# Stacked context rows, and one stationary tile for both parts of the last keys' probabilities

## The chip, the cores and the metric

The kernel runs on one core of one Trainium2 chip. The metric is the device time of one execution in microseconds. Three runs of the kernel before gave 2991.22, 2992.26 and 2995.03 us; their median is 2992.26 us. A separate execution was profiled.

## The reference

A gated cross-attention layer is followed by a gated mixture-of-experts layer. x is 4 x 2048 x 512, the context is 4 x 154 x 384, all in float32:

```
q = layernorm(x) @ Wq;  k = context @ Wk;  v = context @ Wv      # 16 heads of 64
attn = softmax(q k^T / 8);  out = (attn v) @ Wo + bo
x = x + tanh(g_xattn) * out
logits = layernorm(x) @ router_w;  each token goes to one of 8 experts (capacity 1024)
x = x + tanh(g_ffn) * gate * (gelu(token @ w1[e]) @ w2[e])
```

The change touches the computation of v from the context and the product of the attention probabilities with v.

## The kernel before

**High and low parts.** TensorE multiplies in the format fp32r, which holds fewer bits than float32. Each operand is therefore kept as two parts: the high part is a copy by ScalarE into fp32r, the low part is what remains, computed by VectorE as a subtraction. A product is then three matmuls: low x high, high x low, high x high (`PASSES`, `split_matmul`, whose matmul is line 32). The product of the two low parts is left out.

**Keys.** The context has 154 rows per batch. The first 128 form one tile. The other 26 are called the last keys. Four heads form a quad. For a quad the last keys of its four heads are placed one above the other, 32 rows each, in one tile of 128 rows.

**Setup block** (lines 104 to 380, to about 82 us). The weights are loaded in ten pieces: pieces 0 to 3 are `wk`, 4 and 5 `wv`, 6 and 7 `wq`, 8 and 9 `wo`. They go through two buffers called `raw`. ScalarE makes the high part of a piece (line 266), VectorE the low part (line 296), and SP loads piece n+2 once piece n is split (line 176). The tuple `ORDER` fixes in which order SP, ScalarE and VectorE take these steps ("W") and those of the keys ("K", one per quad) and values ("V", one per batch). TensorE follows the same order through its semaphores. For each batch it computes four banks of v, each by nine matmuls of 128x512: for both halves of the heads, once from the first 128 context rows and once from `ctx_last`. `ctx_last` holds the 26 last rows of a batch four times over (24 copies by VectorE, line 318), since the four heads of a quad stand one above the other. ScalarE and VectorE move a bank into `stage`; a bank of the last keys takes four instructions of 32x128 on each of them, one for each head position (lines 280 and 309). SP writes `stage` to DRAM (line 201). The block ends when all stores have landed and the first `xT` is ready.

**Attention block** (lines 383 to 1218). A group is 512 tokens in four tiles of 128; there are 16 groups. A group has 16 units: unit u is quad u // 4 and tile u % 4. Each engine runs a list of steps written out by hand for a unit, and semaphores tie the lists together. Four units (a quad) are called a round here. In a round TensorE computes:

- at its first unit, `attend` for the quad before (line 632): two banks, each nine matmuls of 128x512, three for each of two heads and three for the last keys of the pair, whose moving operand is `probsT[:, s, 4, :]`;
- at its first unit, before `attend`, the transposes of the probabilities; the fifth, of the last keys (line 630), goes into the bank `LAST`, and at the first tile of a quad it waits until VectorE has read this bank for the quad before (semaphore `last_lo`);
- the queries of the next quad (two times twelve matmuls). The first of them write the bank of `attend`'s first half, and so wait for the low part of `attnT` (semaphore `attn_lo`);
- four times `project` and `scores`.

At the fourth unit of a round VectorE runs: low part of the probabilities, reciprocal, `add_projection` of tile 2, `row_max`, for unit 11 a low part of `xT`, then `last_part` (line 947), `add_projection` of tile 3 (line 959) and for unit 11 another low part of `xT`. At the next unit follow `row_max` (line 931) and the low parts of `attnT` (line 913). ScalarE runs its `last_part` (line 839) between two `exp` steps (line 824). At the next unit it runs first `exp` and then the high parts of `attnT` (line 808). Two more steps of TensorE bear on the round ends: `route` (line 680), which for unit 8 waits for `add_projection` of tile 3, and the transposes of the next `x` at unit 12, with waits for `xT`.

SP loads the values of a quad from DRAM by six DMAs (lines 513 and 517): at the start for all quads, and later at each change of batch.

**Expert block.** It follows the attention and is not touched.

Of the kernel before, what the change touches and what calls it, by code (L numbers as in the profile page):

```python
# [5 lines left out]
F32 = mybir.dt.float32  # L6
# [7 lines left out]
P = 128  # L14
# [27 lines left out]
def flamingo_block(nc, x, ctx_in, g_xattn, g_ffn, Wq, Wk, Wv, Wo, bo, router_w, w1, w2, out):  # L42
# [20 lines left out]
    VN = 2 * 4 * DH + 2 * DH  # L63
# [10 lines left out]
    values_dram = nc.dram_tensor("values_dram", (B, QUADS, P, VN), F32, kind="Internal").ap()  # L74
    x1_dram = nc.dram_tensor("x1_dram", (T + 1, D), F32, kind="Internal").ap()
# [29 lines left out]
def setup_block(nc, stack, sb, env):  # L105
# [5 lines left out]
    (RT, RL, ROWS, REM, PAIR, KN, VN) = [env[k] for k in ("RT", "RL", "ROWS", "REM", "PAIR", "KN", "VN")]  # L111
    ctx_in, keys_dram, values_dram, x1_dram, slots_dram = [env[k] for k in (
        "ctx_in", "keys_dram", "values_dram", "x1_dram", "slots_dram")]
# [7 lines left out]
    ctx_last = sb(stack, "ctx_last", [P, 2, CC, B, 4, 32], F32R)  # L121
    STAGE = max(B * KN, QUADS * VN)
# [14 lines left out]
    raw_hi, raw_split = sem("raw_hi"), sem("raw_split")  # L137
# [18 lines left out]
    assert len(pieces) == 10 and QUADS == 4 and B == 4  # L156
    USES = 4

    def stored_by(n):


        return 16 * (min(n, QUADS) // 2 + 2 * (max(n - QUADS, 0) // 2))
# [10 lines left out]
    def _(sp):  # L173
# [13 lines left out]
        for what, n in ORDER:  # L187
            if what == "W":
                if n + 2 < len(pieces):
                    sp.wait_ge(raw_split, n + 1)  # L190
                    load_piece(n + 2)
                if n == 5:
                    sp.dma_start(x_in[:, :, :], x_tiles[:, 0:TILES, :]).then_inc(x0_loaded, 16)
            elif what == "K":
                sp.wait_ge(bank_lo, USES * (n + 1))
                sp.dma_start(keys_dram[:, n].rearrange("b p n -> p b n"),
                             stage[:, n % 2, 0:B * KN].bitcast(F32).rearrange("p (b n) -> p b n", b=B)).then_inc(stored[n % 2], 16)
            else:
                for half in range(2):
                    sp.wait_ge(bank_lo, USES * (QUADS + n) + 2 * half + 2)  # L200
                    sp.dma_start(values_dram[n, 2 * half:2 * half + 2].rearrange("q p n -> p q n"),
                                 stage[:, n % 2, 2 * half * VN:2 * (half + 1) * VN].bitcast(F32).rearrange(
                                     "p (q n) -> p q n", q=2)).then_inc(stored[n % 2], 16)
# [5 lines left out]
        for s in stored:  # L209
            sp.wait_ge(s, stored_by(QUADS + B))  # L210

    @block.gpsimd
    def _(pool):
# [17 lines left out]
        pool.memset(ctx_last[:, :, :, :, :, :].rearrange("p s c b j n -> p (s c b j n)").bitcast(F32), 0.0).then_inc(last_zeroed, 1)  # L231
# [8 lines left out]
    def value_parts(b, m, s):  # L240


        half, last = m // 2, m % 2
        to = stage[:, b % 2, 0:QUADS * VN].rearrange("p (q n) -> p q n", q=QUADS)[:, 2 * half:2 * half + 2, :]
        bank = psum[:, 4 + m, :].rearrange("p (q n) -> p q n", q=2)
        if not last:
            return [(to[:, :, 4 * DH * s:4 * DH * (s + 1)], bank)]
        return [(to[32 * j:32 * j + 32, :, DH * (8 + s):DH * (9 + s)], bank[32 * j:32 * j + 32, :, DH * j:DH * (j + 1)])
                for j in range(4)]
# [7 lines left out]
    def _(act):  # L257
# [4 lines left out]
        for what, n in ORDER:  # L262
# [8 lines left out]
            use = USES * (n if what == "K" else QUADS + n)  # L271
            if use >= 2 * USES:
                act.wait_ge(stored[n % 2], stored_by(use // USES))
            for m in range(USES):
                act.wait_ge(bank_ready, use + m + 1)
                if what == "K":
                    ins = act.activation(key_part(n, m, HI), psum[:, 4 + m, 0:PAIR].rearrange("p (b m) -> p b m", b=2), ACT.Copy)
                else:
                    for dst, src in value_parts(n, m, HI):
                        ins = act.activation(dst, src, ACT.Copy)  # L280
                ins.then_inc(bank_hi, 1)
# [5 lines left out]
    def _(dve):  # L287
# [4 lines left out]
        for what, n in ORDER:  # L292
            if what == "W":
                flat, w, _ = piece_views(n)
                dve.wait_ge(raw_hi, n + 1)
                dve.tensor_tensor(w(LO), flat, w(HI).bitcast(F32), ALU.subtract).then_inc(raw_split, 1)
# [4 lines left out]
            use = USES * (n if what == "K" else QUADS + n)  # L301
            for m in range(USES):
                dve.wait_ge(bank_hi, use + m + 1)
                if what == "K":
                    ins = dve.tensor_tensor(key_part(n, m, LO), psum[:, 4 + m, 0:PAIR].rearrange("p (b m) -> p b m", b=2),
                                            key_part(n, m, HI).bitcast(F32), ALU.subtract)
                else:
                    for (dst, src), (hi, _) in zip(value_parts(n, m, LO), value_parts(n, m, HI)):
# [1617 lines left out]
```

## Time and profile before

| | |
|---|---|
| median of three runs | 2992.26 us |
| profiled execution, its own time | 2998.44 us |
| its span | 2996.7 us |
| mean granted TensorE clock | 0.985 |
| busy: TensorE, VectorE, ScalarE, GpSimd | 2887.4, 1851.1, 1554.3, 1324.6 us |

The span is the time from the first to the last instruction of the profiled execution. An engine is busy while one of its instructions is in flight. Matmuls are pipelined, so TensorE's busy time counts a matmul until its modelled end, which lies past the start of the next. The weight loads (PEld) overlap with the matmuls. The granted clock is the share of full speed.

### The profile page before, as it was taken

Reading aid. Unit: us, or ns where it says so; the run is one execution under the profiler, and the core shown is the slowest. Engines: PE = TensorE matmul, PEld = TensorE weight load, DVE = VectorE, ACT = ScalarE, POOL = GpSimd, SP = SyncE. Lnnn points to the kernel's source line nnn. Section 1 sums busy time; section 2 is a strip of 40 time slices with the busy share of each in tenths; the row PEclk is TensorE's granted clock in tenths of the full one; section 3 lists DMA queues with packets and bytes.
Section 4 is the critical chain, followed back from the end, with each engine's and each line's share of the span. In section 5 each row is a group of like instructions: output and inputs, shape, how many; then the busy total and the mean of one; then the engine's idle time right before and its main releaser. Section 6 shows DMA issues by size and latency. Waiting matters only on the chain. (4 is left out here: it accounts for less than half of the span.)

```text
span 2996.7 us, 47848 instructions
## 1 busy us (share of the span) xinstructions
PE 2887.4 (96%) x14607; PEld 2429.6 (81%) x14607; DVE 1851.1 (62%) x3596; ACT 1554.3 (52%) x4121; POOL 1324.6 (44%) x1266
## 2 busy tenths in 40 slices
PE   8899999999999999999983999999999999999998
PEld 7688888888888888888873888878788887878886
DVE  6576677776767766777754474554747464554733
ACT  4455555555555555555533555555555555555553
POOL 1333334333333333343323756565574656565552
PEclk9999999999999999999995999999999999999999
DMA  7311031110211112111102333332333333233322
GB/s 250 81 57 41 30 86 46 56 56 24 76 60 42 56 44 58 59 42 56 43 29 78 111 107 120 102 120 90 122 112 118 108 110 128 87 122 98 117 77 71
DMA packets 166050, 246.59 MB, mean 82 GB/s; under 512 B 37289, under 2 KB 82577, under 8 KB 165959
## 3 DMA queue, kind: packets, MB, share of 16 engines
q1 hardware_dynamic: 148551, 197.09, 20.8%
q0 software_dynamic: 17408, 48.48, 5.2%
q8 instruction: 33, 0.54, 0.1%
q14 instruction: 58, 0.48, 0.1%
HBM read 186.69 MB, written 60.75 MB: 83 GB/s over the span
## 5 line engine op out<-in xcount | busy, mean ns | idle before, releaser
L32 PE MATMUL psum<-wh,hT 128*128 128x512 f32 x3072 | 714.5, 390 | 0.0
L1175 POOL TENSOR_TENSOR probs<-exp_scores,inv_sums 128x512 f32<-128x512 f32 (+1 forms) x512 | 348.9, 703 | 822.0 <-PE psum L630 462.1
L32 PEld LDWEIGHTS psum<-wh,hT 128*128 128x128 f32 x3072 | 574.7, 188 | 118.5
L32 PE MATMUL psum<-xb,wa 128*128 128x512 f32 x2688 | 629.4, 391 | 24.6 <-POOL xb L1824 9.9
L32 PEld LDWEIGHTS psum<-xb,wa 128*128 128x128 f32 x2688 | 504.8, 189 | 139.1 <-ACT p_copy L1520 14.3
L824 ACT ACTIVATE exp_scores<-psum,neg_max 128x154 f32<-128x154 f32 x1024 | 383.3, 391 | 77.4 <-DVE neg_max L931 75.3
L32 PE MATMUL psum<-wo,attnT 128*128 128x512 f32 x1536 | 413.1, 404 | 1.4 <-DVE attnT L913 1.4
L32 PE MATMUL psum<-xT,wq 128*128 128x512 f32 x1536 | 383.9, 398 | 5.7 <-PEq L97 4.2
L32 PEld LDWEIGHTS psum<-xT,wq 128*128 128x128 f32 x1536 | 289.0, 189 | 75.0 <-issue 4.5
L32 PEld LDWEIGHTS psum<-wo,attnT 128*128 128x128 f32 x1536 | 270.6, 189 | 46.9 <-DVE attnT L913 1.8
L32 PE MATMUL psum<-probsT,values 128*128 128x512 f32 x1152 | 282.1, 398 | 0.2
L32 PE MATMUL psum<-keys,qT 128*128 128x308 f32 x1536 | 265.5, 308 | 5.3 <-ACT exp_scores L824 3.0
L1705 DVE TENSOR_TENSOR psum<-psum,u_copy 128x512 f32<-128x512 f32 x64 | 44.7, 699 | 339.2 <-PE psum L32 339.2
L32 PEld LDWEIGHTS psum<-keys,qT 128*128 128x128 f32 x1536 | 234.0, 188 | 22.0 <-ACT exp_scores L824 3.5
L32 PEld LDWEIGHTS psum<-probsT,values 128*128 128x128 f32 x1152 | 212.7, 189 | 44.8 <-issue 0.5
L834 ACT ACTIVATE probsT<-psum 128x512 fp32r<-128x512 f32 x256 | 152.8, 597 | 183.3 <-PE psum L630 183.3
L824 ACT ACTIVATION_READ_ACCUMULATOR exp_scores<-psum,neg_max 128x1 f32 x1024 | 213.2, 208 | 0.0
L931 DVE TENSOR_REDUCE neg_max<-psum 128x4 f32<-128x616 f32 x256 | 203.4, 794 | 9.9 <-PE psum L32 3.6
L808 ACT ACTIVATE qT<-psum 128x512 fp32r<-128x512 f32 x128 | 76.5, 598 | 248.7 <-PE psum L32 248.7
L1817 POOL TENSOR_TENSOR wh<-w_raw,wh 128x512 fp32r<-128x512 f32 x128 | 170.4, 1350 | 70.4 <-ACT wh L1513 70.4
L1723 DVE TENSOR_TENSOR hT<-kept,hT 128x512 fp32r<-128x512 f32 x128 | 147.4, 1157 | 81.4 <-ACT hT L1551 81.4
L941 DVE TENSOR_TENSOR probsT<-psum,probsT 128x512 fp32r<-128x512 f32 x256 | 175.2, 684 | 26.6 <-ACT probsT L834 25.8
(185 smaller groups left out, 4116.5 us busy)
## 6 DMA issues: line engine op xcount, KB each, us to landing
w_raw<-in_L_ffn_w_dram SPq DMA_DIRECT2D x256, 256.0 KB, 2.8
w_raw<-in_L_ffn_w_dram SPq DMA_DIRECT2D x64, 512.0 KB, 4.5
x_in<-in_x_dram SPq DMA_DIRECT2D x16, 1024.0 KB, 5.2
partial<-in_x_dram SPq DMA_DIRECT2D x64, 256.0 KB, 2.7
x_dram<-x SPq DMA_DIRECT2D x16, 1024.0 KB, 5.2
out_dram<-x SPq DMA_DIRECT2D x16, 1024.0 KB, 7.2
values_dram<-stage SPq DMA_DIRECT2D x8, 640.0 KB, 4.0
keys_dram<-stage SPq DMA_DIRECT2D x4, 1232.0 KB, 7.5
```

What stands on the lines that cost most here:

```text
L32: ins = pe.matmul(out, stationary(s), moving(m), start=first and n == 0, stop=last and n == len(PASSES) - 1, skip_group_check=added)
L808: act.activation(dst, psum[:, bank, :], ACT.Copy, scale=scale).then_inc(done, 1)
L824: ins = act.activation(exp_scores[:, u % 2, h, :], psum[:, 2 * (u % 2) + h // 2, M * (h % 2):M * (h % 2 + 1)], ACT.Exp, bias=neg_max[:, u ...
L834: act.activation(probsT[:, HI, 0:4, P * t:P * (t + 1)], psum[:, TRANSPOSED, :].rearrange("p (h n) -> p h n", h=4), ACT.Copy).then_inc(prob ...
L931: dve.tensor_reduce(neg_max[:, u % 2, :].rearrange("p (i h) -> p i h", i=2), src, AX.X, ALU.max, negate=True).then_inc(max_ready, 1)
L941: dve.tensor_tensor(probsT[:, LO, 0:4, P * t:P * (t + 1)], psum[:, TRANSPOSED, :].rearrange("p (h n) -> p h n", h=4), probsT[:, HI, 0:4, P ...
L1175: ins = pool.tensor_tensor(probs[:, cols].rearrange("p (h n) -> p h n", n=wide)[:, :, 0:n], exp_scores[:, u % 2, :, first:first + n], inv_ ...
L1705: dve.tensor_tensor(psum[:, W_BANK, :], psum[:, W_BANK, :], u2_copy[:, :], ALU.add).then_inc(c12_ready, 1)
L1723: dve.tensor_tensor(hT[:, j % 4, LO, :], kept[:, j - FC, :], hT[:, j % 4, HI, :].bitcast(F32), ALU.subtract).then_inc(hT_lo, 1)
L1817: pool.tensor_tensor(wh2[:, j % 4, LO, :], raw2[:, j % 4, :], wh2[:, j % 4, HI, :].bitcast(F32), ALU.subtract).then_inc(w2_lo_pool, 1)
```

## The change

In the setup the last 26 rows of all four batches are stacked in one tile (4 x 32 rows) instead of four tiles with four copies each. Its product with `wv` takes two banks in place of eight, and is written to a DRAM tensor of its own, `lasts_dram`. The values step "V" now covers two batches, and a step "L" follows for the stacked rows. The low parts of pieces 6 and 8 are made by GpSimd instead of VectorE. `ORDER` places pieces 6 and 7 ahead of the first values.

In the attention the last keys' probabilities of a head pair have one tile, `lastT[:, i, :]`: 64 rows hold the high part, the other 64 rows the low part. Two matmuls take the place of three: one against the low values, one against the high values in both halves of the rows. ScalarE and VectorE now each run two instructions on 64 partitions in place of one on 128. The values of a quad are loaded by ten DMAs in place of six.

```
-    ctx_last = sb(stack, "ctx_last", [P, 2, CC, B, 4, 32], F32R)
+    ctx_last = sb(stack, "ctx_last", [P, 2, CC, B, 32], F32R)
+    POOL_PIECES = (6, 8)
     ORDER = (("W", 0), ("W", 1), ("K", 0), ("W", 2), ("K", 1), ("W", 3), ("W", 4), ("K", 2), ("W", 5), ("K", 3),
-             ("W", 6), ("V", 0), ("W", 7), ("V", 1), ("W", 8), ("V", 2), ("W", 9), ("V", 3))
+             ("W", 6), ("W", 7), ("V", 0), ("W", 8), ("V", 1), ("W", 9), ("L", 0))
...
     # gpsimd, setup
+        def split_piece(n):
+            flat, w, _ = piece_views(n)
+            pool.wait_ge(raw_hi, n + 1)
+            pool.tensor_tensor(w(LO), flat, w(HI).bitcast(F32), ALU.subtract).then_inc(raw_split_pool, 1)
+        split_piece(6)
         pool.wait_ge(stats0_ready, 1)
         pool.tensor_tensor(rstd0[:, :], var_eps0[:, :], half_neg[:, :], ALU.pow).then_inc(rstd0_ready, 1)
+        split_piece(8)
...
     # vector, setup
-                        for j in range(4):
-                            dve.tensor_copy(ctx_last[:, s, c, :, j, 0:REM], src).then_inc(last_ready, 1)
+                        dve.tensor_copy(ctx_last[:, s, c, :, 0:REM], src).then_inc(last_ready, 1)
...
     # tensor, setup
-        for b in range(B):
+        for n in range(2):
             for m in range(USES):
-                half, last = m // 2, m % 2
+                b, half = 2 * n + m // 2, m % 2
...
+        pe.wait_ge(last_ready, 2 * CC)
+        for m in range(2):
+            pe.wait_ge(bank_lo, USES * (step_of("L", 0) - 1) + m + 1)
+            for c in range(CC):
+                ins = split_matmul(pe, psum[:, 4 + m, :], lambda s: ctx_last[:, s, c, :, :].rearrange("p b n -> p (b n)"),
+                                   lambda s: wv[:, s, c, 512 * m:512 * (m + 1)], c == 0, c == CC - 1)
+            ins.then_inc(bank_ready, 1)
...
     # sync, attention, load_values
             for j in range(4):
+                sp.dma_start(parts[rows, HI, :, cols],
+                             lasts[:, HI, 4 * q:4 * q + 4, :].rearrange("r (i j) d -> r i j d", j=2)[:, :, j % 2, :])\
+                  .then_inc(values_loaded[q], 16)
+                sp.dma_start(parts[rows, LO, j // 2, cols], lasts[:, LO, 4 * q + j, :]).then_inc(values_loaded[q], 16)
...
     # tensor, attention: transposes_probs, attend
-                pe.wait_ge(last_lo, QUADS * g + q)
+                pe.wait_ge(last_lo, 2 * (QUADS * g + q))
...
-                pe.wait_ge(last_lo, n + 1)
...
+            for m, col in enumerate((VP * i, VP * i + DH)):
+                split_matmul(pe, psum[:, ATTEND_BANK[i], :],
+                             lambda s: values[:, q, col + 2 * VP * s:col + 2 * VP * s + P],
+                             lambda s: probsT[:, s, 2 * i + m, :], m == 0, False)
+            pe.wait_ge(last_lo, 2 * n + i + 1)
+            for s in (LO, HI):
+                col = VL + 2 * P * s + P * i
+                ins = pe.matmul(psum[:, ATTEND_BANK[i], :], values[:, q, col:col + P], lastT[:, i, :], start=False, stop=s == HI)
             ins.then_inc(attn_ready, 1)
...
     # scalar, attention
-            act.activation(probsT[:, HI, 4, :].rearrange("p (t n) -> p t n", t=TILES),
-                           psum[:, LAST, :].rearrange("p (t n) -> p t n", t=TILES), ACT.Copy).then_inc(last_hi, 1)
+            act.activation(lastT[TOP, 0, :], psum[TOP, LAST, :], ACT.Copy).then_inc(last_hi, 1)
+            act.activation(lastT[BOTTOM, 1, :], psum[BOTTOM, LAST, :], ACT.Copy).then_inc(last_hi, 1)
...
     # vector, attention
+        def last_part(g, q, i):
+            high, low = ((TOP, BOTTOM), (BOTTOM, TOP))[i]
+            dve.wait_ge(last_hi, 2 * (QUADS * g + q) + i + 1)
+            dve.tensor_tensor(lastT[low, i, :], psum[high, LAST, :], lastT[high, i, :].bitcast(F32), ALU.subtract).then_inc(last_lo, 1)
...
-                        last_part(g, q)
+                        last_part(g, q, 0)
+                        last_part(g, q, 1)
```

## Rows read from the trace of the kernel before

**Rows 1.** Busy times of one group (columns: engine busy us and instruction count, clock, DMA)
```profile
477.19:568.82 91.63, 91.59 (x520) 78.62 (x519) 64.87 (x137) 49.44 (x175) 33.07 (x43) 1.00 0.14 46
```

**Rows 2.** Timeline of TensorE, first V matmuls (start us, us, engine, line, operation)
```profile
42.20 2.24 PE L32 MATMUL psum<-wv,ctxT 128*128 128x512 f32 x9
44.27 2.23 PE L32 MATMUL psum<-wv,ctx_last 128*128 128x512 f32 x9
```

**Rows 3.** Groups of equal shape (busy us, mean ns | idle before)
```profile
L32 PE MATMUL psum<-probsT,values 128*128 128x512 f32 x1152 | 282.1, 398 | 0.2
L32 PE MATMUL psum<-keys,qT 128*128 128x308 f32 x1536 | 265.5, 308 | 5.3 <-ACT exp_scores L824 3.0 <-DVE qT L915 2.3
L947 DVE TENSOR_TENSOR probsT<-psum,probsT 128x512 fp32r<-128x512 f32 x64 | 43.6, 681 | 0.0
L309 DVE TENSOR_TENSOR stage<-psum,stage 32x128 fp32r<-32x128 f32 x32 | 9.1, 286 | 4.1 <-ACT stage L280 3.6
L1809 POOL TENSOR_TENSOR wa<-block_sums,wa 128x1024 fp32r<-128x1024 f32 x62 | 151.8, 2448 | 0.0
```

**Rows 4.** Timeline of TensorE, first queries after the end of unit 3
```profile
573.54 2.96 PE L32 MATMUL psum<-xT,wq 128*128 128x512 f32 x12
```

**Rows 5.** Timeline of VectorE, end of unit 3
```profile
568.17 0.68 DVE L947 TENSOR_TENSOR probsT<-psum,probsT 128x512 fp32r<-128x512 f32 x1
568.77 0.74 DVE L959 SCALAR_TENSOR_TENSOR x<-psum,tanh_g,partial 128x512 f32<-128x512 f32 x1
569.43 0.79 DVE L931 TENSOR_REDUCE neg_max<-psum 128x4 f32<-128x616 f32 x1
572.36 0.69 DVE L913 TENSOR_TENSOR attnT<-psum,attnT 128x512 fp32r<-128x512 f32 x1 [0.16 <-ACT attnT L808]
```

**Rows 6.** Timeline of ScalarE, end of unit 3
```profile
570.25 0.39 ACT L824 ACTIVATE exp_scores<-psum,neg_max 128x154 f32<-128x154 f32 x1 [0.37 <-DVE neg_max L931]
```

**Rows 7.** Timeline of TensorE, a restart
```profile
93.33 0.41 PE L32 MATMUL psum<-keys,qT 128*128 128x308 f32 x1 [1.41 <-DVE qT L915]
```

**Rows 8.** Timeline of VectorE, what that restart waited for
```profile
92.59 0.69 DVE L915 SCALAR_TENSOR_TENSOR qT<-psum,qT 128x512 fp32r<-128x512 f32 x1 [3.78 <-ACT qT L808]
```

**Rows 9.** Timeline of VectorE, after the end of unit 15
```profile
643.18 0.69 DVE L913 TENSOR_TENSOR attnT<-psum,attnT 128x512 fp32r<-128x512 f32 x1 [2.14 <-ACT attnT L808]
```

**Rows 10.** Timeline of TensorE, first queries after unit 15
```profile
644.33 2.96 PE L32 MATMUL psum<-xT,wq 128*128 128x512 f32 x12
```

**Rows 11.** Timeline of VectorE, ends of units 7 and 11
```profile
590.33 0.74 DVE L959 SCALAR_TENSOR_TENSOR partial<-psum,tanh_g,partial 128x512 f32<-128x512 f32 x1
...
617.18 0.74 DVE L959 SCALAR_TENSOR_TENSOR partial<-psum,tanh_g,partial 128x512 f32<-128x512 f32 x1
```

**Rows 12.** Timeline of TensorE, ends of units 7 and 11
```profile
591.29 0.96 PE L680 MATMUL psum<-wr,xn2T 128*128 128x8 f32 x8
...
618.72 4.39 PE L32 MATMUL psum<-probsT,values 128*128 128x512 f32 x18
```

**Rows 13.** Timeline of VectorE in the setup
```profile
20.53 3.03 DVE L318 CAST ctx_last<-ctxT 128x104 fp32r<-128x104 f32 x24
...
37.49 1.76 DVE L296 TENSOR_TENSOR wv<-raw,wv 128x1536 fp32r<-128x1536 f32 x1 [2.14 <-ACT wv L266]
...
77.19 1.19 DVE L309 TENSOR_TENSOR stage<-psum,stage 32x128 fp32r<-32x128 f32 x4 [1.53 <-ACT stage L280]
```

**Rows 14.** Timeline of ScalarE in the setup
```profile
42.72 1.92 ACT L266 ACTIVATE wq<-raw 128x2048 fp32r<-128x2048 f32 x1
```

**Rows 15.** Timeline of SP's DMA issues
```profile
39.28 0.37 SPq L176 DMA_DIRECT2D raw<-in_L_xattn_Wq_dram  x1
...
91.61 3.06 SPq L517 DMA_DIRECT2D values<-values_dram  x4
```

**Rows 16.** DMAs issued near 39.3 and near 78.8 us (KB each, us to landing)
```profile
raw<-in_L_xattn_Wq_dram SPq DMA_DIRECT2D x1, 1024.0 KB, 5.9
...
values_dram<-stage SPq DMA_DIRECT2D x1, 640.0 KB, 3.1
```

More of the change, by code:

```diff
@@ L62, in flamingo_block @@
     KN = 2 * 2 * M
-    VN = 2 * 4 * DH + 2 * DH
+    VN = 2 * 4 * DH
+    LN = 2 * INNER
     SCALE = float(DH) ** -0.5
@@ L152, in setup_block, with uses, step_of, stored_by @@
     V_PIECE = 4
+    POOL_PIECES = (6, 8)
     ORDER = (("W", 0), ("W", 1), ("K", 0), ("W", 2), ("K", 1), ("W", 3), ("W", 4), ("K", 2), ("W", 5), ("K", 3),
[L155 to L156 removed]
+             ("W", 6), ("W", 7), ("V", 0), ("W", 8), ("V", 1), ("W", 9), ("L", 0))
+    STEPS = [step for step in ORDER if step[0] != "W"]
+    assert len(pieces) == 10 and QUADS == 4 and B == 4 and B * 32 == P
     USES = 4
[L159 to L162 removed]
+    def uses(what):
+        return 2 if what == "L" else USES
+    def step_of(what, n):
+        return STEPS.index((what, n))
+    def stored_by(k):
+        return sum(32 if STEPS[j][0] == "V" else 16 for j in range(k % 2, k, 2))
     def piece_views(n):
@@ L238, in key_part, with value_part, last_part, part @@
         return stage[:, q % 2, 0:B * KN].rearrange("p (b s i m) -> p b s i m", b=B, s=2, i=2)[:, 2 * hb:2 * hb + 2, s, i, :]
-    def value_parts(b, m, s):
-        half, last = m // 2, m % 2
[L244 to L249, printed above, removed]
+    def value_part(n, m, s):
+        c, half = m // 2, m % 2
+        to = stage[:, n % 2, c * BV:(c + 1) * BV].rearrange("p (q n) -> p q n", q=QUADS)[:, 2 * half:2 * half + 2, :]
+        return to[:, :, 4 * DH * s:4 * DH * (s + 1)], psum[:, 4 + m, :].rearrange("p (q n) -> p q n", q=2)
+    def last_part(m, s):
+        return stage[:, 0, INNER * s + 512 * m:INNER * s + 512 * (m + 1)], psum[:, 4 + m, :]
+    def part(what, n, m, s):
+        if what == "K":
+            return key_part(n, m, s), psum[:, 4 + m, 0:PAIR].rearrange("p (b m) -> p b m", b=2)
+        return value_part(n, m, s) if what == "V" else last_part(m, s)
     def ctx_views(c, s):
@@ L270, in _ @@
                 continue
[L271 to L281, printed above, removed]
+            k = step_of(what, n)
+            if k >= 2:
+                act.wait_ge(stored[k % 2], stored_by(k))
+            for m in range(uses(what)):
+                act.wait_ge(bank_ready, USES * k + m + 1)
+                dst, src = part(what, n, m, HI)
+                act.activation(dst, src, ACT.Copy).then_inc(bank_hi, 1)
         for c in range(KC):
@@ L300, in _ @@
                 continue
[L301 to L308, printed above, removed]
-                        ins = dve.tensor_tensor(dst, src, hi.bitcast(F32), ALU.subtract)
-                ins.then_inc(bank_lo, 1)
+            k = step_of(what, n)
+            for m in range(uses(what)):
+                dve.wait_ge(bank_hi, USES * k + m + 1)
+                dst, src = part(what, n, m, LO)
+                dve.tensor_tensor(dst, src, part(what, n, m, HI)[0].bitcast(F32), ALU.subtract).then_inc(bank_lo, 1)
             if (what, n) == ("K", 0):
```

79 lines of the change are left out of this document (38 added, 41 removed).

## The prediction, made before the changed kernel was run

> **What bounds the kernel now.** I read the page first: TensorE is the engine that is nearly always busy. Whether that is a bound in the attention is told by the busy times of one of its 16 groups [rows 1]: in 91.63 us TensorE has a matmul in flight for 91.59, VectorE works 64.87, ScalarE 49.44. So every matmul lies on the path. That says what a removed matmul is worth, not what an added VectorE instruction costs. For this I read the timelines around the four round ends of one group (after units 3, 7, 11 and 15), engine by engine [rows 4 to 12]: TensorE does not wait there, but VectorE works back to back, and its results come only some 0.1 to 0.5 us before TensorE asks for them. Last I read the timelines of the setup [rows 13 to 16].
>
> **Matmuls removed in the attention.** Nine matmuls of 128x512 take 44.27 - 42.20 = 2.07 us [rows 2], so one costs 0.230 us. `attend` runs 1152 / 9 = 128 times [rows 3] and loses one matmul each: 128 x 0.230 = 29.4 us, or 0.46 us for each of 64 rounds, if nothing else becomes late.
>
> **What is added.** The last keys' part was one ScalarE copy and one VectorE subtraction of 681 ns per round [rows 3]; it becomes two of each on 64 partitions. Does half the height cost half? The nearest row is the 32x128 eviction of the setup, 286 ns [rows 3]. From 128 to 512 columns that is 395 ns more, 1.03 ns a column, with 32 partitions at one end and 128 at the other, so height seems to cost nothing and the second half costs a whole instruction. Bounds for it: 0.29 us (a 64-partition one as cheap as that row) and 0.68 us. I take the distance of two starts, 568.77 - 568.17 = 0.60 us [rows 5]. The Trainium skill has a rule that speaks against the change: "VectorE: DVE Perf Modes", section "The TRN2 errata — SBUF-src ops pay a fixed extra latency per instruction", gives a float32 subtraction (N+151)/0.96 ns for N columns, with no term for partitions. That is 691 ns at 512 and 291 at 128; the trace's 681 and 286 agree. By this rule two half-height instructions are two whole ones; if height counted, the second would be nearly free and rival 2 below would hold. On ScalarE the second copy falls into idle time before the next `exp` (0.5 us a round if that cover were gone). On VectorE it stands ahead of the fourth `add_projection` and the next `row_max`, so both come 0.60 us later. The `last_lo` wait inside `attend` brings nothing: the transpose into LAST in the round's first unit, ahead of `attend`, waits for both halves already.
>
> **End of unit 3.** `row_max` starts at 570.03 instead of 569.43 [rows 5]. `exp` waits for it and begins 0.60 later than at 570.25 [rows 6]; ScalarE's high part of `attnT` stands behind `exp`, and the low part, which had waited for ScalarE alone, starts at 572.96 instead of 572.36 [rows 5] and ends at 573.65. The next queries write the same bank and wait for it. TensorE restarts 0.05 us after such an end (93.33 after 92.59 + 0.69) [rows 7, 8], so at 573.70. Before, they began at 573.54 [rows 4]; with 0.46 us less matmul and the wait for LAST of some 0.2 us they could have begun at 573.3. The whole gain is spent and the round is 0.16 us longer. A restart also has its weight load uncovered: that first matmul took 0.41 us, the mean of its kind is 0.308 [rows 3, 7]. I write 0.16 to 0.26.
>
> **End of unit 15.** The same chain: the low part ends 643.18 + 0.69 and the queries start at 644.33 [rows 9, 10]; the slack is 0.41 after the 0.05, so 0.60 - 0.41 = 0.19 to 0.29 us longer.
>
> **End of unit 7.** `route` waits for the fourth `add_projection`: 590.33 + 0.74 + 0.60 + 0.05 = 591.72 against 591.29 [rows 11, 12], 0.43 late; minus 0.46 this is -0.03 to +0.07. The route's own matmuls then cover `exp`.
>
> **End of unit 11.** `attend` waits for the third low part of `xT`. That stands behind the second half (0.60) and `add_projection` (569.43 - 568.77 = 0.66), which started at 617.18 [rows 5, 11]: it starts at 618.44, ends at 619.13, and `attend` starts at 619.18 against 618.72 [rows 12], 0.46 late; gain 0.46, sum 0.
>
> Unit 3: 16 times 0.16 to 0.26; unit 15: 15 times 0.19 to 0.29; unit 7: 15 times -0.03 to 0.07; unit 11 about 0; the last round keeps some 0.4 of gain. That is +5 to +9 us; I take **+7 us** for the attention, not -29. Within a round all engines follow TensorE, so the shift neither grows nor heals.
>
> **Setup.** (a) 24 copies into `ctx_last` become 6: 3.03 us becomes 0.76, 2.27 less on VectorE [rows 13], ahead of the split that releases the load of piece 4, on which ScalarE's next step waits. With it K2's evictions and K3's matmuls come some 2 us earlier, and the first V matmul starts behind the split of piece 5 (37.49 + 1.76 [rows 13]), the bias and one low part, at about 40.1 instead of 42.20 [rows 2]. (b) V had 16 groups of nine matmuls, it has 8, and 2 for the stacked rows: 54 x 0.230 = 12.4 us less. (c) Piece 7 now stands ahead of V's evictions on ScalarE and VectorE. Its load is issued at 39.28 [rows 15] and landed 5.9 us later [rows 16], at 45.2; ScalarE's 1.92 us [rows 14], VectorE's split (1.76 for 1536 columns, so 2.29 for 2048) and a first low part of 0.69 make 50.1, while TensorE has filled its four banks at 40.1 + 8.3 = 48.4: a new wait of 1.7 us. Then V runs to 58.4, the stacked rows to 62.6. (d) Two pieces are split on POOL, 2.45 us for 1024 columns [rows 3], so 4.9 us each; the first frees the load of piece 8 at about 46, which lands near 53, beside the V matmuls. ScalarE takes piece 9 after V's last eviction, to 61.1, VectorE splits it to 64.1, the last low part ends at 65.4. Its store of 1 MB lands at 69.9 (the last one before, 640 KB, took 3.1 us [rows 16]). Before, the last low part ended at 78.38 [rows 13] and its store landed near 81.9, with which the attention begins. So -12.0; bounds -13 and -7 (pieces 7 and 8 each landing some 3 us late on VectorE's and ScalarE's way). I take **-11.5 us**. The attention's start issues 16 more DMAs at 3.06 / 4 us or less [rows 15]: `partial` comes up to 8 us later, about when POOL first needs it; cost nothing, at most 2 us. The same DMAs at the changes of batch have a whole round to land.
>
> **Sum.** The profiled run's own time is 2998.44 (span 2996.7): -11.5 + 7 gives 2993.9. The median of the runs lies 6.2 us below the profiled one: **2988 us**. A measurement of this kernel can tell 0.2%, 6 us, from no change; the forecast is just inside.
>
> **Rivals.**
> 1. *The gain comes through.* If neither the queries' bank nor the route bound, -29.4 would stay: 2992 - 11.5 - 29.4 = 2951 us. For it: TensorE idles 0.04 us a group in rows 1. Against it: slack of 0.5 us and less at every round end. 6%.
> 2. *Half of it.* The second half costs 0.3 to 0.45 us (toward the lower bound), or the chain has more slack than one group shows. Each 0.1 us less is 64 x 0.1 = 6.4 us until the 0.46 is whole: at 0.40 us the time is 2975. 20%.
> 3. *Slower: the shift of partitions costs.* The new subtraction reads partitions 0 to 63 of the bank and writes 64 to 127 of `lastT`, or the other way; no row shows such an operation. Each 0.1 us that it adds to one instruction is 0.2 us on the chain at 64 round ends, 12.8 us. From 0.03 us on it eats the remaining -4; at 0.1 us the time is 3001. Against it: nothing in the rows either way, only that evictions at four heights share one mean. 12%.
> 4. *The setup gives little.* ScalarE held by piece 7 and both POOL pieces late: -5 instead of -11.5, 2994. 12%.
> 5. *The forecast*, attention +5 to +9, setup -13 to -10: 2985 to 2992. 50%.
>
> The range takes in 2, 4 and 5: 2974 to 2997. Faster by over 0.2% (under 2986.3): 1, 2 and a third of 5, 0.41; within it: the rest of 5, 4 and a little of 3, 0.44; slower 0.15.
>
> **What would show it.** The period of a group, 91.63 us in rows 1: I expect 92.0 to 92.2; under 90.5 the stalls are wrong. TensorE's waits on `lastT`, `attnT`, `xT` and `partial`, some 15 each, instead of none. Two `lastT` subtractions of 0.68 us each per round. V matmuls from 40 us, one wait near 48, the attention beginning near 70. The prediction is wrong if the attention lies over 5 us from +7, or the attention begins after 75.

## The result

The changed kernel takes **3038.08 us** (median of four runs, 3037.64 to 3038.47) against 2993.65 for the kernel before on the same chip: a ratio of 1.0145 with the interval 1.0132 to 1.0158. It is 44 us slower. The forecast was 2988, the range 2974 to 2997: both missed it, and the sign was missed too. The profiled run of the changed kernel took 3038.22 us, its span is 3036.5.

First the busy line of its page (engine, busy us, share of the span, instructions).

```profile
PE 2896.0 (95%) x14425; PEld 2409.2 (79%) x14425; DVE 1890.8 (62%) x3610; ACT 1583.9 (52%) x4155; POOL 1331.5 (44%) x1268
```

**The setup.** The timeline of TensorE in the setup (start us, us, engine, line, operation, and in brackets the idle time before with what ended it):

```profile
39.42 8.52 PE L32 MATMUL psum<-wv,ctxT 128*128 128x512 f32 x36
49.36 8.65 PE L32 MATMUL psum<-wv,ctxT 128*128 128x512 f32 x36 [1.43 <-DVE stage L329]
57.85 4.29 PE L32 MATMUL psum<-wv,ctx_last 128*128 128x512 f32 x18
```

And SP's DMA issues in its timeline:

```profile
64.94 0.35 SPq L219 DMA_DIRECT2D lasts_dram<-stage  x1
70.40 0.38 SPq L549 DMA_DIRECT2D x_in<-in_x_dram  x1
```

The V matmuls start at 39.42 instead of 42.20 [rows 2], wait once, and the store of the last values is issued at 64.94. The attention begins at 70.4 instead of 81.9.

**The attention.** Its groups, by the busy times of a group (window, its length, busy us of PE, PEld, DVE, ACT and POOL with their instructions, granted clock, DMA share, GB/s), answer to [rows 1]:

```profile
191.89:285.75 93.86, 91.86 (x511) 77.14 (x511) 68.19 (x140) 51.73 (x177) 33.17 (x42) 1.00 0.16 46
572.07:667.50 95.43, 93.53 (x511) 78.29 (x511) 68.24 (x140) 51.74 (x177) 32.99 (x42) 0.98 0.13 44
```

Two kinds of group are there. One takes 93.86 us with the clock at 1.00, and two of the 14 inner groups are like it. The other takes 95.43 with the clock at 0.98, and there are twelve. Before, all 14 took 91.6. TensorE has fewer matmuls than in [rows 1] (511 records for 520) but is busy no shorter, and it idles 1.9 to 2.0 us of the group instead of 0.04. What it idles for stands in its waits between 200 and 1560 us (total us, times, longest):

```profile
PE psum L658 <- DVE lastT L978: 9.1, 28, 0.4
PE psum L710 <- DVE partial L988: 6.8, 15, 0.5
PE psum L614 <- DVE partial L988: 5.8, 14, 0.4
PE psum L32 <- DVE attnT L943: 2.8, 13, 0.3
```

The releaser is VectorE each time. The prediction named waits on `lastT`, `attnT`, `xT` and `partial`, some 15 each. Three are there, `lastT` at two round ends; in the place of `xT` stands one step earlier in its chain, the transposes of x (L614), which wait for `partial`. VectorE's own timeline at the end of unit 7 answers to [rows 5, 11]:

```profile
686.57 0.75 DVE L988 SCALAR_TENSOR_TENSOR partial<-psum,tanh_g,partial 128x512 f32<-128x512 f32 x1
687.24 0.79 DVE L961 TENSOR_REDUCE neg_max<-psum 128x4 f32<-128x616 f32 x1
688.06 1.41 DVE L978 TENSOR_TENSOR lastT<-psum,lastT 64x512 fp32r<-64x512 f32 x2
689.50 0.75 DVE L988 SCALAR_TENSOR_TENSOR partial<-psum,tanh_g,partial 128x512 f32<-128x512 f32 x1
```

Read the starts, not the durations. Before, at the end of unit 3, the subtraction and `add_projection` of [rows 5] had this `row_max` ahead of them:

```profile
567.46 0.79 DVE L931 TENSOR_REDUCE neg_max<-psum 128x4 f32<-128x616 f32 x1
```

It started at 567.46, the one subtraction at 568.17 and `add_projection` at 568.77: 1.31 us from the first to the last. Here it is 689.50 - 687.24 = 2.26 us. The change adds 0.95 us to this chain, not the 0.60 of the prediction. From `row_max` to the first subtraction it is 0.82 us where it was 0.71. The other 1.44 us hold two steps of 0.72, where the step before was 0.60. The duration of the instructions has hardly moved (688 ns where it was 681 [rows 3]):

```profile
L978 DVE TENSOR_TENSOR lastT<-psum,lastT 64x512 fp32r<-64x512 f32 x128 | 88.1, 688 | 4.0
L869 ACT ACTIVATE lastT<-psum 64x512 fp32r<-64x512 f32 x64 | 37.8, 591 | 0.0
```

What went is the overlap: an instruction used to start about 0.08 us before the one in front of it had ended, and here each of three starts some 0.03 us behind it.

The second loss is seen in TensorE's timeline at the route of unit 8 and the `attend` behind it:

```profile
689.52 0.33 PE L658 MATMUL psum<-ident,probs 128*128 128x128 f32 x1
690.30 1.95 PE L710 MATMUL psum<-wr,xn2T 128*128 128x8 f32 x16 [0.45 <-DVE partial L988]
692.11 2.19 PE L32 MATMUL psum<-probsT,values 128*128 128x512 f32 x6
694.10 1.05 PE L675 MATMUL psum<-lastT,values 128*128 128x512 f32 x2
694.95 2.21 PE L32 MATMUL psum<-probsT,values 128*128 128x512 f32 x6
```

The same stretch by windows of 1 us (columns as for the groups above):

```profile
691.50:692.50 1.00, 1.00 (x9) 0.96 (x9) 0.21 (x2) 1.00 (x6) 0.93 (x1) 1.00 0.00 0
692.50:693.50 1.00, 1.00 (x5) 0.81 (x4) 0.57 (x1) 0.54 (x4) 0.44 (x2) 0.74 0.00 0
693.50:694.50 1.00, 1.00 (x3) 0.74 (x3) 0.00 (x0) 0.00 (x0) 0.00 (x0) 0.50 0.00 0
694.50:695.50 1.00, 1.00 (x4) 0.78 (x3) 0.00 (x0) 0.31 (x1) 0.00 (x0) 0.50 0.00 0
695.50:696.50 1.00, 1.00 (x4) 0.81 (x3) 0.68 (x1) 0.29 (x1) 0.00 (x0) 0.56 0.00 0
696.50:697.50 1.00, 1.00 (x6) 0.78 (x6) 0.01 (x1) 0.00 (x0) 0.00 (x0) 1.00 0.00 0
```

The granted clock (third column from the end) is 1.00, then 0.74, 0.50, 0.50, 0.56, and 1.00 again. The four windows lose 0.26 + 0.50 + 0.50 + 0.44 = 1.70 us of clock, so for some 3.4 us TensorE runs at 1.2 GHz instead of 2.4. These four windows of `attend` hold 3 to 5 matmuls each. Ahead of the fall TensorE waited 0.45 us and then did 1.95 us of matmuls of 8 columns, the route. It has 8 matmuls in the program and 16 records in the trace. [rows 12] shows only the first 8 records, since its window ended there; in whole, before, it took 1.85 us with no wait ahead of it:

```profile
591.29 1.85 PE L680 MATMUL psum<-wr,xn2T 128*128 128x8 f32 x16
```

One fall costs 95.43 - 93.86 = 1.57 us. In each of the 12 inner groups that have one it begins 24.4 to 25.8 us behind the group's start, which is the end of this route or the `attend` behind it. None of the 14 inner groups before has a fall.

So there are three questions for the runs: whether the two halves of the change add up, whether the 0.35 us more per round end is the lost overlap, and what the clock falls for.

### The profile page after: what moved, and what is told of

The parts are those of the page before. It is cut to its first block and busy times, and to the rows that moved or that the text cites. A ratio compares the mean times of both kernels' runs of the same rounds, so it can differ in the third digit from the quotient of the medians.

```text
span 3036.5 us, 47645 instructions
## 1 busy us (share of the span) xinstructions
PE 2896.0 (95%) x14425; PEld 2409.2 (79%) x14425; DVE 1890.8 (62%) x3610; ACT 1583.9 (52%) x4155; POOL 1331.5 (44%) x1268
## 5 line engine op out<-in xcount | busy, mean ns | idle before, releaser
L32 PE MATMUL psum<-probsT,values 128*128 128x512 f32 x768 | 221.1, 427 | 0.5
L961 DVE TENSOR_REDUCE neg_max<-psum 128x4 f32<-128x616 f32 x256 | 203.3, 794 | 10.8 <-PE psum L32 4.4
L945 DVE SCALAR_TENSOR_TENSOR qT<-psum,qT 128x512 fp32r<-128x512 f32 x128 | 88.6, 692 | 154.1 <-ACT qT L838 152.9
```

What stands on the lines that cost most here:

```text
L32: ins = pe.matmul(out, stationary(s), moving(m), start=first and n == 0, stop=last and n == len(PASSES) - 1, skip_group_check=added)
L945: ins = dve.scalar_tensor_tensor(out=which(LO), in0=psum[:, bank, :], scalar=scale, in1=which(HI).bitcast(F32), op0=ALU.mult, op1=ALU.subt ...
L961: dve.tensor_reduce(neg_max[:, u % 2, :].rearrange("p (i h) -> p i h", i=2), src, AX.X, ALU.max, negate=True).then_inc(max_ready, 1)
```

## The experiments

Each time is a median beside the kernel before on the same chip. A diff is against the changed kernel unless the text says otherwise.

**The halves, each alone.** The first run has the new setup and the old attention (cut to the matmuls; the other steps of the last keys go back with them):

```
-            pe.wait_ge(last_lo, 2 * n + i + 1)
-            for s in (LO, HI):
-                ...
-                ins = pe.matmul(psum[:, ATTEND_BANK[i], :], values[:, q, col:col + P], lastT[:, i, :], start=False, stop=s == HI)
+            parts = ((VP * i, 2 * VP, 2 * i), (VP * i + DH, 2 * VP, 2 * i + 1), (VL + P * i, 2 * P, 4))
+            for m, (col, per_part, chunk) in enumerate(parts):
+                ins = split_matmul(...)
```

> Setup of the changed kernel, attention of the kernel before (nine matmuls, one full-height high and low part; values loaded from the new DRAM tensor by six DMAs). Theory: the setup gave its 11.5 us (attention begins at 70.4 instead of 81.9) and the attention lost all the rest, so 2993.7 - 11.5 = 2982 us, group period 91.6. Rival: the new setup also harms the attention (partial loaded later, other DMAs): then 2988 or more, and a longer first group.

Measured: 2985.04 us, ratio 0.9972 (0.9961 to 0.9982), a gain of 9.5 us. Its groups take what they took before:

```profile
189.74:281.35 91.61, 91.57 (x521) 78.59 (x520) 64.83 (x136) 49.49 (x175) 33.22 (x43) 1.00 0.17 46
```

The second has the old setup and the new attention (the stacked tile is filled from the old values, by 14 DMAs where there were 6); the diff is against the kernel before:

```
-            parts = ((VP * i, 2 * VP, 2 * i), (VP * i + DH, 2 * VP, 2 * i + 1), (VL + P * i, 2 * P, 4))
...
+            pe.wait_ge(last_lo, 2 * n + i + 1)
+            for s in (LO, HI):
+                ...
+                ins = pe.matmul(psum[:, ATTEND_BANK[i], :], values[:, q, col:col + P], lastT[:, i, :], start=False, stop=s == HI)
```

> Setup of the kernel before, attention of the changed one (values loaded by 14 DMAs a quad). Theory: the two parts add up, so 3038.1 + 11.5 = 3049.6 us, group period 95.4. Rival: part of the loss hangs on the new setup: 3040 or less.

Measured: 3050.55 us, ratio 1.0190 (1.0173 to 1.0207), 56.0 us slower. The halves add up: -9.5 + 56.0 = 46.5, and the whole change costs 44.4. All the loss is the attention's. Here too 12 of the 14 inner groups have a fall of the clock.

**Is it the lost overlap?** Both copies and both subtractions on all 128 partitions, so that every VectorE instruction there starts on partition 0. The same count of instructions, the parts of the two heads not placed where the changed kernel has them:

```
-            act.activation(lastT[TOP, 0, :], psum[TOP, LAST, :], ACT.Copy).then_inc(last_hi, 1)
+            act.activation(lastT[:, 0, :], psum[:, LAST, :], ACT.Copy).then_inc(last_hi, 1)
...
-            dve.wait_ge(last_hi, 2 * (QUADS * g + q) + i + 1)
+            dve.wait_ge(last_hi, 2 * (QUADS * g + q) + 2)
-            dve.tensor_tensor(lastT[low, i, :], psum[high, LAST, :], lastT[high, i, :].bitcast(F32), ALU.subtract)
+            dve.tensor_tensor(lastT[:, i, :], psum[:, LAST, :], lastT[:, i, :].bitcast(F32), ALU.subtract)
```

> As the changed kernel, but both copies and both subtractions of the last keys run on all 128 partitions of the bank (so the tiles hold high or low parts where they should hold the other; the count of instructions and their columns stay). Theory A (what costs is that an instruction which starts on other partitions than the one ahead of it does not overlap it): the chain from row_max to add_projection shrinks from 2.26 to 1.91 us, starts 0.60 us apart again, some 0.35 us x 4 rounds x 16 = 22 us gained: 3016, and 2996 if with it the granted clock no longer falls once a group. Rival B (two instructions in place of one are the whole cost, whatever their partitions): 3038 as the changed kernel.

Measured: 2999.57 us, ratio 1.0021 (1.0011 to 1.0031), 38.5 us faster than the changed kernel and close to theory A without falls (2996). VectorE's timeline at the end of a unit 7:

```profile
671.53 0.79 DVE L961 TENSOR_REDUCE neg_max<-psum 128x4 f32<-128x616 f32 x1
672.23 1.28 DVE L977 TENSOR_TENSOR lastT<-psum,lastT 128x512 fp32r<-128x512 f32 x2
673.43 0.74 DVE L987 SCALAR_TENSOR_TENSOR partial<-psum,tanh_g,partial 128x512 f32<-128x512 f32 x1
```

The busy times of one of its groups:

```profile
559.57:651.91 92.34, 91.67 (x511) 77.08 (x511) 67.08 (x140) 51.29 (x179) 33.12 (x42) 1.00 0.14 45
```

From `row_max` to `add_projection` it is 673.43 - 671.53 = 1.90 us, 0.59 more than before: just what the prediction took for the second subtraction. A group takes 92.34 instead of 91.6, and one of 14 has a fall of the clock. Twice the elements, and 0.36 us less in each chain: the changed kernel pays for where its halves start, not for what they do.

**Is it the shift?** Rival 3 blamed the writing to other partitions than were read. Here each subtraction writes over the high part that it read, on the same 64 partitions; the low part is not where `attend` looks for it (the tile is also zeroed once at the start):

```
-            dve.tensor_tensor(lastT[low, i, :], psum[high, LAST, :], lastT[high, i, :].bitcast(F32), ALU.subtract)
+            dve.tensor_tensor(lastT[high, i, :], psum[high, LAST, :], lastT[high, i, :].bitcast(F32), ALU.subtract)
```

> As the changed kernel, but each low part is written over its high part, on the same 64 partitions that it reads (so the low part stands where the high part should, and the other half of the tile is zero). Theory A: only the second subtraction and the instruction behind it start elsewhere than the one ahead, so two of three overlaps stay lost: row_max to first subtraction 0.71 us, then 0.72 and 0.72, about 7 us gained: 3031. Rival C (reading at one height and writing at another is what costs): the whole 0.35 us a round comes back, 3016 or less.

Measured: 3025.64 us, ratio 1.0107 (1.0090 to 1.0124), 12.4 us faster than the changed kernel, where theory A had 7; it has 9 groups with a fall of the clock instead of 12. Its chain:

```profile
584.97 0.79 DVE L961 TENSOR_REDUCE neg_max<-psum 128x4 f32<-128x616 f32 x1
585.67 1.40 DVE L978 TENSOR_TENSOR lastT<-psum,lastT 64x512 fp32r<-64x512 f32 x2
587.11 0.75 DVE L988 SCALAR_TENSOR_TENSOR partial<-psum,tanh_g,partial 128x512 f32<-128x512 f32 x1
```

Without the shift the first subtraction starts 0.70 us after `row_max` again, as before. The other two steps are still 0.72: 587.11 - 585.67 = 1.44. In this kernel the first subtraction reads and writes from partition 0 as `row_max` did; the second moves to 64, and `add_projection` moves back. In the changed kernel the first one also writes elsewhere than the last instruction wrote, and loses the third overlap. One lost overlap is 0.12 us, with or without a shift, and the periods of groups without a fall follow: 92.37 (none lost), 93.34 (two), 93.87 (three), which is close to four round ends times 0.12 us each: 0.48 a group for one.

The Trainium skill states this, as a model, in "VectorE: DVE Perf Modes", section "Two Vector instructions with no wait between them": an instruction whose input or output starts in another quadrant of 32 partitions than the last one's in that memory is held until all earlier ones have finished. The trace agrees in all nine steps seen here, held or not. The page has no price for it; these runs give 0.11 to 0.12 us. The prediction used another section of the same page, for the duration, and not this one.

**Where the chain bites.** Two orders of the changed kernel's own instructions. In the first ScalarE evicts `attnT` ahead of `exp` at unit 4, 8, 12 and 0, so that the queries' bank no longer hangs on `row_max`:

```
+                    if do1:
+                        attn_part(g1, q1, 0)
                     if do2:
                         exp(g2, u2)
                     if do1:
-                        attn_part(g1, q1, 0)
```

> As the changed kernel, but at the first unit of a round ScalarE makes the high part of attnT's first half ahead of exp instead of behind it. Theory (the chain row_max, exp, attnT, queries binds at the ends of units 3 and 15): the waits of the queries for attnT vanish and some 0.2 us at two of four round ends come back, the waits for lastT stay: 3038 - 2 x 16 x 0.2 = 3031. Rival (the wait for lastT ahead of it is the one that counts and attnT's is only its shadow): 3038.

Measured: 3020.97 us, ratio 1.0090 (1.0073 to 1.0106): 17 us better than the changed kernel. Theory had 7. In its profiled run (3016.07 us, the fastest of its four) groups take 93.2 without a fall and 94.8 with one, 0.65 less than 93.87 and 95.43; that is 9 us over 14 groups. The rest of the gain is falls, 7 of 14 instead of 12 in this run. The waits on `lastT` stay (9.2 us in 28), so this order treats the waits for `attnT` alone.

In the second the first half of `attend` is issued ahead of the route of unit 8, so that TensorE has work while VectorE adds the projection:

```
+                    if do1:
+                        attend(g1, q1, 0)
                     ...
-                        attend(g1, q1, 0)
```

> As the changed kernel, but TensorE computes attend's first half ahead of the route at unit 8, so the wait for add_projection is covered by full matmuls. Theory (the wait of 0.8 us and the route's 16 short matmuls behind it let the granted clock fall to 1.2 GHz for 3 us in most groups): no fall in any group or hardly one, period about 93.5 where 95.4 was the rule; 14 x 1.6 + 15 x 0.3 = 26 us gained, 3012. Rival (the fall has another cause, such as the other waits or the power of the matmuls): the falls stay, only the wait of 0.4 to 0.8 us goes, 3030.

Measured: 3031.69 us, ratio 1.0122 (1.0105 to 1.0139). My theory that the pause ahead of the route makes the clock fall had it that the falls would go. They did not, and the rival's 3030 came out: 10 of 14 groups still have one, now right behind the route, where TensorE meets another short wait:

```profile
PE psum L32 <- DVE logits L1034: 4.0, 15, 0.3
```

The wait ahead of the route is not needed for a fall.

**What the clock falls for.** Three runs. Two take the kernel before, which has the route but no pauses, and make VectorE late for it with reductions of `bias` that nobody reads, behind the subtraction of unit 7. Two reductions, of 512 and 256 columns:

```
+                    if u == 7 and prev:
+                        for k in range(2):
+                            dve.tensor_reduce(scratch[:, k:k + 1], bias[:, 0:512 >> k], AX.X, ALU.max)
```

> The kernel before with two reductions more on VectorE (512 and 256 columns into a scratch tile, about 1 us) after last_part of unit 7, nothing else changed: the route then waits for add_projection some 0.8 us, as in the changed kernel. Theory: the granted clock falls once in most groups here too, 15 x (0.8 + 0.1) + 13 x 1.6 = 34 us: 3028, groups of 92.4 and of 94.1. Rival (the wait alone, the clock untouched): 2994.5 + 14 = 3008.

Measured: 3012.20 us, ratio 1.0052 (1.0035 to 1.0069). TensorE waits 0.6 us ahead of each route and hardly anywhere else, and 3 of 14 groups have a fall: neither most groups, as theory had it (3028), nor none, as the rival had it (3008). Its waits of TensorE:

```profile
PE psum L682 <- DVE partial L961: 8.2, 14, 0.6
```

Two groups that follow each other, without a fall and with one:

```profile
481.20:573.65 92.45, 91.83 (x522) 78.63 (x520) 65.73 (x138) 49.47 (x175) 33.07 (x43) 1.00 0.14 45
573.65:667.77 94.12, 93.50 (x521) 79.78 (x520) 65.69 (x138) 49.44 (x175) 33.04 (x43) 0.98 0.13 44
```

Three reductions of 512 columns, so that it waits longer:

```
+                        for k in range(3):
+                            dve.tensor_reduce(scratch[:, k:k + 1], bias[:, :], AX.X, ALU.max)
```

> The kernel before with three reductions of 512 columns after last_part of unit 7 instead of two (some 2 us): the route waits about 1.7 us. With a wait of 0.8 us the clock fell in 3 of 14 groups. Theory (a longer pause makes the fall more frequent): a fall in at least 10 of 14 groups, 2995 + 15 x 1.8 + 12 x 1.6 = 3041. Rival (falls are not tied to this pause): again 3 or fewer, 3027.

Measured: 3035.59 us (two runs), ratio 1.0139 (1.0118 to 1.0160). The wait is 1.5 us, and 9 of 14 groups have a fall, where I had put 10 or more:

```profile
PE psum L682 <- DVE partial L961: 21.6, 15, 1.5
```

Two groups again, without a fall and with one:

```profile
668.80:762.16 93.36, 91.89 (x521) 78.73 (x520) 66.56 (x139) 49.35 (x175) 33.04 (x43) 1.00 0.15 47
762.16:857.10 94.94, 93.45 (x522) 79.81 (x520) 66.58 (x139) 49.35 (x175) 33.05 (x43) 0.98 0.24 69
```

The third keeps all pauses of the changed kernel and shortens the route of unit 8 to a quarter, one matmul of 8 columns a tile instead of four; three quarters of its products are left out:

```
-                for c in range(KC):
+                for c in range(KC if half else 1):
...
-                                    start=c == 0, stop=c == KC - 1)
+                                    start=c == 0, stop=not half or c == KC - 1)
```

> As the changed kernel, but the route at unit 8 computes one matmul per tile instead of four (so three quarters of the products of its first two tiles are left out of the routing logits). All waits ahead of it stay. Theory (a fall needs the wait and the 1.8 us of short matmuls behind it together): no falls, period 93.87 - 1.35 = 92.5, 3038 - 13 x 1.6 - 15 x 1.35 = 2997. Rival (the waits alone make it fall): falls in most groups as in the changed kernel, 3018.

Measured: 2994.89 us, ratio 1.0004 (0.9994 to 1.0013). The timeline shows the same wait, four records of the route (two matmuls) instead of 16, and an `attend` whose six matmuls take 1.63 us instead of 2.19; none of the 14 inner groups has a fall.

```profile
490.24 0.61 PE L710 MATMUL psum<-wr,xn2T 128*128 128x8 f32 x4 [0.46 <-DVE partial L988]
490.71 1.63 PE L32 MATMUL psum<-probsT,values 128*128 128x512 f32 x6
```

One of its groups:

```profile
467.46:559.91 92.45, 90.45 (x499) 75.83 (x499) 68.07 (x140) 51.53 (x177) 33.08 (x42) 1.00 0.13 45
```

The matmuls left out are worth 93.87 - 92.45 = 1.4 us a group; the other 1.57 us, in 12 groups, are the clock's. So what makes the clock fall in most groups is both together: the long run of short matmuls and pauses near it. Either alone leaves it at 1.00, as the kernel before (the whole route without pauses) and this run (the pauses with a quarter of the route) show.

**Giving the chain back its slack.** The matmul that the change saves is only worth its 0.46 us a round if VectorE's chain ends earlier. At the first unit of a round ScalarE evicts `attnT` first, and VectorE makes its low part earlier; at the fourth, both subtractions and the projection go ahead of `row_max`. Two copies of `xT` on ScalarE and one low part on VectorE move too; the cut shows VectorE's fourth unit:

```
-                    if do2:
-                        row_max(g2, u2)
-                    if u == 11 and nxt:
-                        x_lo(g + 1, 1)
                     if cur:
                         last_part(g, q, 0)
                         last_part(g, q, 1)
+                    if u == 11 and nxt:
+                        x_lo(g + 1, 1)
                     if do1:
                         add_projection(g1, q1, 3)
                     ...
+                    if do2:
+                        row_max(g2, u2)
```

> As the changed kernel, with VectorE's order at the fourth unit of a round changed to lastT, lastT, xT, add_projection, xT, row_max, and ScalarE's to put attnT's first half ahead of the first unit's exp (for unit 12 the xT copies ahead of exp too). Theory (the removed matmuls are worth 0.46 us a round as soon as no VectorE result comes late): TensorE's waits in the attention vanish, period 91.6 - 1.84 = 89.8, 2985 - 15.5 x 1.84 = 2957. Rival (lost overlaps make VectorE itself late somewhere else in the round): period over 91, 2978 or more.

Measured: 2981.30 us, ratio 0.9963 (0.9949 to 0.9978), faster than both kernels. None of the 14 inner groups has a fall. But the group still takes 91.53 us, not the 89.8 of theory: the rival's bounds (over 91, 2978 or more) hold. There is a new wait, for the normalised rows:

```profile
PE psum L699 <- DVE xn L999: 8.0, 14, 0.7
PE psum L32 <- DVE attnT L944: 3.6, 13, 1.4
```

This wait of some 0.6 us a group lies at unit 5, about 15 us ahead of the route of unit 8. So a kernel with the whole route and a pause away from it keeps the clock at 1.00.

The next run moves `row_max` back ahead of the projection in units 3 and 15 alone, where `exp` waits for it, and places one of the statistics of unit 4 ahead of `attnT`'s low part and the reciprocal behind it. The diff is against the run above, and the cut shows the first of these:

```
                         last_part(g, q, 1)
+                    if u in (3, 15) and do2:
+                        row_max(g2, u2)
                     ...
-                    if do2:
+                    if u in (7, 11) and do2:
                         row_max(g2, u2)
```

> The reordered kernel with three more moves on VectorE: at the ends of units 3 and 15 row_max stands ahead of the fourth add_projection, at unit 4 one of the two statistics fills VectorE's wait for ScalarE, and the reciprocal follows attnT's first low part. In the reordered kernel TensorE still waited 0.6 us a group for the normalised rows (xn) and 0.2 to 0.6 us for attnT after units 3 and 15. Theory (removed matmuls count as soon as nothing comes late): the period goes from 91.5 to about 90.1, 2981 - 15 x 1.4 = 2960. Rival (VectorE's load itself now binds the stretch from unit 3 to 5): period above 91, 2974 or more.

Measured: **2962.16 us** (2961.13 to 2966.40), ratio 0.9896 (0.9879 to 0.9913), the best kernel here. In a group of the attention TensorE idles 0.15 us, and the clock stays at 1.00:

```profile
460.05:550.34 90.29, 90.14 (x513) 76.98 (x512) 68.03 (x140) 51.30 (x177) 32.95 (x43) 1.00 0.14 46
```

A group takes 90.3 us, 1.3 under the 91.6 of before. Four rounds times the 0.46 us of the removed matmuls would be 1.84; so seven tenths of the removed work come through, with the halves still in place. No run tried this order with the old attention; TensorE idled 0.04 us of a group there [rows 1], so the order alone had next to nothing to win.

## Why the prediction was wrong

**Right: the setup.** It was worked out step by step and the steps held: V matmuls from 39.42 (40.1 predicted), one new wait of 1.43 us (1.7), V done at 57.85 and the stacked rows at 62 (58.4 and 62.6), POOL's split 4.63 us (4.9), the last low part at 64.9 (65.4), the attention from 70.4 (81.9 - 11.5). In time the run with the setup alone gains 9.5 us, 5.4 to 11.7 by its interval; 11.5 is at the edge of that. Its trace gives more: its second group starts 13.3 us earlier than before (189.74 against 203.01), but the profiled run before was 4.8 us above its median.

**Right: that the gain would be eaten at the round ends, and where.** TensorE waits at each round end, for `lastT`, `attnT` and `partial` as named, and for `partial` in the place of `xT`. Half the height saves nothing: 688 ns against 681. Rival 1 fell for the kernel as it was changed, and rival 2 with it.

**Wrong: "I take the distance of two starts, 568.77 - 568.17 = 0.60 us".** It measured 0.95 us. The rows that I used have instructions that all start at partition 0 and overlap; the new pair starts at 0 and 64 in turn and does not. The 128-partition run, with the same count of instructions and 0.59 us, shows that the count was priced right and the overlap was left out. Stage by stage, from one start of `attend` to the next (us more than before, for a group without a fall):

| from `attend` after unit | to the one after | predicted | with 0.95 for 0.60 | measured |
|---|---|---|---|---|
| 3 (queries and route) | 7 | 0.13 to 0.33 | 0.83 to 1.03 | 0.93 |
| 7 | 11 | 0 | 0.35 | 0.42 |
| 11 | 15 | 0 | 0 | 0.33 |
| 15 (queries) | 3 | 0.19 to 0.29 | 0.54 to 0.64 | 0.55 |
| sum | | 0.3 to 0.6 | 1.7 to 2.0 | 2.23 |

The measured starts behind the last column are 24.61, 26.15, 21.70 and 21.39 us apart, against 23.68, 25.73, 21.37 and 20.84. The third row was put with unit 15's end in the prediction, and the wait that it holds, for the transpose into LAST, was taken as covered. The 128-partition run too takes 0.77 more a group where the prediction's sum gives 0.3 to 0.6. So some 0.2 to 0.5 us a group is left in both kernels that no run explains.

**Missing: the clock.** The sum has no term for it, since the granted clock is 1.00 in [rows 1] and the prediction took a pause to cost its length and an uncovered weight load. Twelve of the 14 inner groups, and the last one too, had a fall, each of the twelve at 1.57 us, with pauses of 0.1 to 0.45 us.

**The sum as measured.** By the traces: the second group starts at 191.90 instead of 203.01: -11.1 for the setup and the first group. The 14 periods up to the last group take 1332.9 instead of 1282.4 us, +50.5. Of these the instruction count is 14 x (92.37 - 91.60) = 10.8, the lost overlaps 14 x (93.87 - 92.37) = 21.0, the falls 12 x 1.57 = 18.8, together 50.6. What follows adds 0.4. That is +39.8, the difference of the two spans (3036.5 and 2996.7); the medians differ by 44.4, since the profiled run before was 4.8 us above its median. The lost overlaps and the falls, 40 us, are what the prediction lacked. The first of the three, with the removed matmuls already taken off, is 10.8 us where the prediction had +7.

**Rival 3** had the right sign and the right place and gave 3001 us, at 12%. Its mechanism, a price of the shift as such, carries at most a third: without the shift two of three overlaps are still lost and the kernel is at 3025.64. Of the 38.5 us between the changed kernel and the 128-partition one only 12.4 come back. "From 0.03 us on it eats the remaining -4" was the warning: with every round end already at its bound, each 0.1 us on that chain costs 64 x 0.1 us, and the chance given to such a cost should have been larger than 12%. The line that gives 15% to a slower kernel has 3% that no rival accounts for.

What stays open: how much pause, and where, makes the clock fall, and why some groups of one kernel fall and others, with the same steps and waits, do not. Waits of 0.6 us ahead of the route gave 3 falls of 14, waits of 1.5 us gave 9, and the changed kernel's several waits of 0.1 to 0.45 gave 12. Its 64-partition relative without the shift, with nearly the same waits, gave 9. So the wait ahead of the route alone is not enough for most groups, and the run that covers it still has 10 falls; which of the other waits counts is not separated.

## What to carry over

When VectorE works back to back ahead of a waiting TensorE, price a new instruction by the distance of starts, and look at which partition it and its neighbours start on: each change of the start costs an overlap, here 0.12 us. A removed matmul is worth nothing as long as another engine's chain sets the round's end; reorder that chain first, and here the loss of 1.5% became a gain of 1.0%. Where short matmuls lie near a pause, read the granted clock in narrow windows: with pauses of under half a microsecond, a fall cost 1.6 us more in 12 of 14 groups.

## What the runs showed of the hardware

Not expected, with its number:

- Two VectorE instructions that start on the same partitions overlap by some 0.08 us (0.79 us long, next start 0.71 later). If the input or output starts on other partitions (64 instead of 0 here), the next start is 0.82 later, behind the end.
- A subtraction of 64x512 takes as long as one of 128x512 (688 and 681 ns), and a copy of 64x512 on ScalarE 591 ns. So two halves take twice the time of one whole.
- The granted clock fell to 0.50 for some 3.4 us after a wait of 0.45 us and 1.95 us of 8-column matmuls in 12 of 14 groups, and the same wait with a quarter of these matmuls left it at 1.00 in all 14.
